# One block for the first norm and projection, own-queue loads on ScalarE, and a new order in the second mixture

### What is the reference?

```python
x = x + attn_a(layernorm(x))    # x: (2, 1024, 128), 16 heads of 8, causal
x = x + ffn(layernorm(x))       # 64 experts of width 64, 6 chosen per token, and a shared one
x = x + attn_b(layernorm(x))    # latent keys and values, scores times a decay
x = x + ffn(layernorm(x))       # the same weights as above

def attn_a(x):
    q = x @ Wq + bq
    kv_latent = gelu(x @ Wkd + bkd)
    lat = kv_latent[..., :32] + kv_latent[..., 32:]
    kv = lat @ Wku + bku
    k, v = kv[..., :128], kv[..., 128:]
    return softmax(causal(q k^T / sqrt(8))) v @ Wo + bo

def ffn(x):
    scores = sigmoid(x @ gate_w.T) + gate_bias   # best 4 of 8 groups, then the top 6
    h = silu(x @ eg_w.T) * (x @ eu_w.T)          # each expert
    return shared + sum over chosen experts of weight * (h @ ed_w.T)
```

### What was edited?

The norm's and the projection's blocks become one, `first_projection`. ScalarE issues the loads of query weights, factors and biases; SyncE issues the others. Each load has the semaphore of those that need it. GpSimd scales the query weights (VectorE did) and clears `q_stack` in eight halves of groups, four of them after that. The first of the 16 jobs starts once the first half of xnT is there, and queries go half by half (all four groups of tokens 0 to 511 first), not group by group; the values come after the second key job. In the second mixture `down(0)` moves from behind unit 6 to behind the first `pick_four`, the second `pick_four` ahead of the downs of its unit, the third one unit earlier, and VectorE weights two units more per step.

```diff
+    queries = [(0, g, k) for k in range(chunks) for g in range(NG)]
+    jobs = queries + [(1, g, k) for g in range(NG) for k in range(chunks)]
+    BY_SCALAR = range(1, 4)
...
         @block.sync
+            for k in range(chunks):
+                sp.dma_start(x[:, part(k), :], x_tiles[:, part(k), :]).then_inc(x_loaded[k], 16)
+            for n, (dst, src) in enumerate(first):
+                if n not in BY_SCALAR:
+                    sp.dma_start(dst.ap(), src).then_inc(landed[n], 16)
...
             for g in range(NG):
-                sp.wait_ge(stacked, (g + 1) * chunks)
+                sp.wait_ge(stacked, jobs.index((0, g, chunks - 1)) + 1)
+                sp.wait_ge(cleared, 2 * (g + 1))
...
         @block.tensor
+            pe.wait_ge(ident_loaded, 16)
+            for t in range(per + 1):
+                turn(t)
+            pe.wait_ge(query_scaled, 1)
+            job(0)
+            for t in range(per + 1, KT):
+                turn(t)
+            pe.wait_ge(first_loaded, needed)
+            latent(0, 0)
+            latent(0, 1)
+            job(1)
+            job(2)
+            latent(1, 0)
+            latent(1, 1)
+            for j in range(3, KEYS):
+                job(j)
+            pe.wait_ge(weight_split, 1)
+            job(KEYS)
+            job(KEYS + 1)
+            for k in range(chunks):
+                values(k)
+            for j in range(KEYS + 2, len(jobs)):
+                job(j)
...
         @block.scalar
+            for n in BY_SCALAR:
+                dst, src = first[n]
+                nc.scalar.dma_start(dst.ap(), src).then_inc(landed[n], 16)
+            act.wait_ge(preset, 1)
+            nc.scalar.activation(warm[:, :], ve[:, 1, :], ACT.Gelu)
...
         @block.vector
-            nc.vector.tensor_scalar(wq[:, :, :], w["wq"][:, :, :], QS, None, ALU.mult).then_inc(scaled, 1)
...
         @block.gpsimd
+            pool.wait_ge(query_loaded, 16)
+            nc.gpsimd.tensor_scalar(wq[:, :, :], w["wq"][:, :, :], QS, None, ALU.mult).then_inc(query_scaled, 1)
+            clear_some(4, 2 * NG)
...
# second_mixture
-    FIRST_DOWN_AT = 6
     def weighted_by(u):
-        return {AHEAD: 6, AHEAD + 1: 8, AHEAD + 2: 8}.get(u, u)
-
-    PICK_AT = {1: AHEAD + 1, 2: AHEAD + 3}
-    picks_at = {PICK_AT.get(n, QUARTERS * n + 1): n for n in range(1, PAIRS // QUARTERS)}
+        return min(u, 6 + 2 * (u - AHEAD))
+
+    picks_at = {max(QUARTERS * n + 1, AHEAD + n): n for n in range(1, PAIRS // QUARTERS)}
...
             for u in range(AHEAD):
                 gate_and_up(u)
-                if u == FIRST_DOWN_AT:
-                    down(0)
...
                 gate_and_up(u)
                 if u == AHEAD:
                     pick_four(0)
+                    down(0)
+                if u == AHEAD + 1:
+                    pick_four(1)
                 for d in range(max(1, downs_by(u - 1) + 1), downs_by(u) + 1):
                     down(d)
-                if u in picks_at:
+                if u in picks_at and u > AHEAD + 1:
                     pick_four(picks_at[u])
```

More of the change, by code:

```diff
@@ L103, in kernel_program @@
         row = lambda a: a.rearrange("(o n) -> o n", o=1)
-        first = {"ident": (ins["ident"], [P, P], F32), "factors": (ins["factors"], [P, 16], F32),
-                 "wq": (ins["wq"], [P, NG, P], F32), "qk_bias": (ins["qk_bias"], [P, 4 * NG], F32),
+        first = {"ident": (ins["ident"], [P, P], F32), "wq": (ins["wq"], [P, NG, P], F32),
+                 "factors": (ins["factors"], [P, 16], F32), "qk_bias": (ins["qk_bias"], [P, 4 * NG], F32),
                  "wkd": (ins["wkd"], [P, 2, LROWS], F32), "bkd": (ins["bkd"], [LROWS, 2], F32),
@@ L141, in kernel_program @@
                 with ExitStack() as norm:
[L142 to L147, removed]
+                    first_projection(nc, phase("norm1", norm), phase("project1", norm), w, x_tok, xnT, v_group, q_flat,
+                                     q_stack, k_stack, bank,
+                                     (ins["x"], ident_loaded, first_loaded, [(w[k], first[k][0]) for k in first],
+                                      later_loaded, [(w[k], later[k][0]) for k in later]))
             with ExitStack() as scope:
@@ L390, in clear, with first_projection @@
     return nc.gpsimd.memset(stack[:, :, :, :].rearrange("p s h t -> p (s h t)").bitcast(U32), 0)
-def project_first(nc, ph, w, xnT, v_group, q_flat, q_stack, k_stack, bank, first):
+def first_projection(nc, norm, ph, w, x, xnT, v_group, q_flat, q_stack, k_stack, bank, loads):
+    x_in, ident_loaded, first_loaded, first, later_loaded, later = loads
     chunks = T // BANK
     per = BANK // P
+    ident = w["ident"]
+    stats = norm.sb("stats", [P, KT, 6], F32)
+    mv = norm.sb("mv", [P, KT, 2], F32)
+    ve = norm.sb("ve", [P, 4, KT], F32)
+    xn = norm.sb("xn", [P, KT, C], F32)
+    warm = norm.sb("warm", [P, KT], F32)
+    (stat_ready, var_ready, preset, rstd_ready, shift_ready, turned, xnT_first, xnT_second) = norm.sem(
+        "stat_ready", "var_ready", "preset", "rstd_ready", "shift_ready", "turned", "xnT_ready", "high_ready")
+    query_loaded, factors_loaded = norm.sem("query_loaded", "factors_loaded")
+    xn_ready = [norm.sem(f"xn_ready{k}") for k in range(chunks)]
+    x_loaded = [norm.sem(f"x_loaded{k}") for k in range(chunks)]
     gelu = ph.sb("gelu", [LROWS, 2, T], F32)
@@ L408, in project_first, with some, part, columns @@
     taken = ph.sb("high_of_low_rows", [P, RING, BANK], F16)
[L409 to L413, removed]
-    factors, stacks = w["factors"], (q_flat, k_stack)
+    (query_scaled, bias_scaled, weight_high, weight_split, gelu_ps, gelu_ready, lat_ready, lat_taken, lat_split, qk_ps,
+     taken_ready, stacked, v_ps, placed, cleared) = ph.sem(
+        "query_scaled", "scaled", "weight_high", "weight_split", "gelu_ps", "gelu_ready", "lat_ready", "lat_taken",
+        "lat_split", "qk_ps", "taken_ready", "stacked", "v_ps", "placed", "cleared")
+    queries = [(0, g, k) for k in range(chunks) for g in range(NG)]
+    jobs = queries + [(1, g, k) for g in range(NG) for k in range(chunks)]
+    KEYS = len(queries)
+    factors, stacks = w["factors"], (q_flat, k_stack)
+    TURNED, RINGED = 2, 4
+    BY_SCALAR = range(1, 4)
+    landed = [ident_loaded, query_loaded, factors_loaded, factors_loaded] + [first_loaded] * (len(first) - 4)
+    needed = 16 * landed.count(first_loaded)
+    def some(k):
+        return range(per * k, per * (k + 1))
+    def part(k):
+        return slice(per * k, per * (k + 1))
     def chunk(k):
         return slice(k * BANK, (k + 1) * BANK)
+    def columns(t):
+        return slice(t % per * P, (t % per + 1) * P)
     with nc.Block() as block:
@@ L421, in _ @@
         def _(sp):
+            x_tiles = x_in.rearrange("(t p) c -> p t c", p=P)
+            for k in range(chunks):
[3 more added lines that the diff above has]
+                    sp.dma_start(dst.ap(), src).then_inc(landed[n], 16)
+            for dst, src in later[:-1]:
+                sp.dma_start(dst.ap(), src).then_inc(later_loaded, 16)
+            dst, src = later[-1]
+            for r in range(0, P, QE):
+                sp.dma_start(dst[r:r + QE, :, :], src).then_inc(later_loaded, 16)
             for g in range(NG):
-                sp.wait_ge(stacked, (g + 1) * chunks)
+                sp.wait_ge(stacked, jobs.index((0, g, chunks - 1)) + 1)
+                sp.wait_ge(cleared, 2 * (g + 1))
                 for h in range(HG):
@@ L431, in _, with turn, latent, job @@
         def _(pe):
[L432 to L439, removed]
+            def turn(t):
+                pe.wait_ge(xn_ready[t // per], t % per + 1)
+                nc.tensor.transpose(bank(TURNED + t // per)[:, columns(t)], xn[:, t, :], ident[:, :]).then_inc(turned, 1)
+            def latent(k, part):
+                if k:
+                    pe.wait_ge(xnT_second, 1)
+                nc.tensor.matmul(bank(2 * k + part)[0:LROWS, :], w["wkd"][:, part, :], xnT[:, chunk(k)],
+                                 start=True, stop=True).then_inc(gelu_ps, 1)
+            def job(j):
+                o, g, k = jobs[j]
                 if j >= RING:
@@ L443, in _ @@
                 if o == 0:
-                    last = nc.tensor.matmul(bank(4 + j % RING), wq[:, g, :], xnT[:, chunk(k)], start=True, stop=True)
-                else:
[L446 to L449, removed]
+                    pe.wait_ge(*((xnT_second, 1) if k else (xnT_first, 1)))
@@ L450, in _, with values @@
+                    last = nc.tensor.matmul(bank(RINGED + j % RING), wq[:, g, :], xnT[:, chunk(k)], start=True, stop=True)
+                else:
+                    pe.wait_ge(lat_split, k + 1)
+                    last = nc.tensor.matmul(bank(RINGED + j % RING), wku[:, g * P:(g + 1) * P], lat3[:, chunk(k)],
                                             start=True, stop=True)
                 last.then_inc(qk_ps, 1)
-            for k in range(chunks):
-                for t in range(per * k, per * (k + 1)):
```

(126 more changed lines are left out.)

### What did one profiled run look like?

One profiled execution on the slowest core, in us unless ns is written; L12 is line 12 of the kernel. 1 busy time (PEld: TensorE's weight loads), 2 busy tenths in 40 slices (PEclk: granted clock), 3 DMA queues, 4 the chain that ended last, 5 costly groups with the idle time before them and its releaser, 6 DMA issues. The chain is left out here.

```text
span 496.3 us, 7936 instructions; the slowest of 8 cores (493.1 to 496.3 us)
## 1 busy us (share of the span) xinstructions
PE 415.2 (84%) x2617; PEld 193.5 (39%) x2617; DVE 351.1 (71%) x928; ACT 309.8 (62%) x571; POOL 192.0 (39%) x226
## 2 busy tenths in 40 slices
PE   2866999899997878899999999836468878868896
PEld 1322434233343233344444444313224444436574
DVE  3599899898986648598677876556688778025674
ACT  4765896398986754755565755425416775956564
POOL 7214366024613225455555555523301010205664
PEclk9976899799999999999999999968566999997999
DMA  5335331203100064000000000000100000000000
GB/s 113 53 95 115 82 82 34 64 3 94 50 1 0 2 153 108 1 2 0 1 0 3 1 1 0 0 2 1 42 0 1 2 0 1 2 1 1 1 2 12
DMA packets 11705, 14.01 MB, mean 28 GB/s; under 512 B 2544, under 2 KB 10224, under 8 KB 11472
## 3 DMA queue, kind: packets, MB, share of 16 engines
q1 hardware_dynamic: 11664, 13.50, 11.6%
HBM read 11.75 MB, written 0.13 MB: 24 GB/s over the span
## 5 line engine op out<-in xcount | busy, mean ns | idle before, releaser
L2210 POOL TENSOR_TENSOR hl_moe<-hidden_moe,hh_moe 128x512 f16<-128x512 f32 x66 | 76.3, 1157 | 69.1 <-ACT hh_moe L1990 69.1
L1166 ACT ACTIVATE prob_attention<-ps 128x512 f32<-128x512 f32 x144 | 75.1, 603 | 23.3 <-PE ps L1114 22.9
L2012 ACT ACTIVATE act_g_moe<-ps 128x512 f32<-128x512 f32 x66 | 39.4, 597 | 57.0 <-PE ps L1669 57.0
L2145 DVE SCALAR_TENSOR_TENSOR gated_moe<-ps,act_g_moe 128x512 f32<-128x512 f32 x64 | 44.2, 691 | 28.3 <-PE ps L1669 24.9
L1089 PE MATMUL ps<-k_stack,q_stack 128*128 128x512 f16 (+1 forms) x192 | 56.1, 365 | 9.0 <-DVE half_max_attention L1259 4.4
L1259 DVE CUSTOM_DVE_ANT_0 junk_attention<-ps,w_causal 128x512 bf16<-128x512 f32 (+3 forms) x128 | 54.9, 484 | 5.1 <-PE ps L1089 4.8
L1667 PE MATMUL ps<-x_halves,wh 128*128 128x512 f16 x132 | 50.3, 381 | 4.8 <-ACT act_g_moe L2012 2.9
L1114 PE MATMUL ps<-q_stack,k_stack 128*128 128x512 f16 (+2 forms) x192 | 51.1, 343 | 1.3 <-ACT prob_attention L1166 1.0
L1668 PE MATMUL ps<-x_halves,wl 128*128 128x512 f16 x132 | 50.0, 379 | 0.0
L1669 PE MATMUL ps<-x_halves,wh 128*128 128x512 f16 x132 | 50.0, 379 | 0.0
L1589 ACT ACTIVATE prob_attention<-ps 128x512 f32<-128x512 f32 (+1 forms) x80 | 39.5, 565 | 16.8 <-PE ps L1535 16.3
(11 more groups left out here) (268 smaller groups left out, 772.8 us busy)
## 6 DMA issues: line engine op xcount, KB each, us to landing
raw_weights_attention<-in_experts SPq DMA_DIRECT2D x33, 192.0 KB, 2.9
q_stack<-q_flat SPq DMA_DIRECT2D x16, 64.0 KB, 2.0
w_k_decay<-in_k_decay SPq DMA_DIRECT2D x1, 960.0 KB, 11.9
w_b_wu<-in_b_wu SPq DMA_DIRECT2D x1, 864.0 KB, 8.4
x_tok<-in_x SPq DMA_DIRECT2D x2, 256.0 KB, 4.0
q_stack<-max_neg_attention SPq DMA_DIRECT2D x32, 1.0 KB
w_b_wq<-in_b_wq SPq DMA_DIRECT2D x1, 512.0 KB, 6.2
q_stack<-q_flat SPq DMA_DIRECT2D x2, 256.0 KB, 3.9
```

The lines of the kernel that those rows point to most:

```text
L1166: nc.scalar.activation(prob[:, n % PROBS, i, 0:width], bank(S_BANKS + t % ST_BANKS)[:, 0:width], ACT.Exp, scale=scale).then_inc(exp_done, 1)
L2145: nc.vector.scalar_tensor_tensor(out=gated[:, u % RING, :], in0=bank(UP + u % UPS)[:, 0:width], scalar=1.0 / (XS * WS), in1=act_g[:, u % R ...
L2210: nc.gpsimd.tensor_tensor(hl[:, u % RING, :], hidden[:, u % RING, :], hh[:, u % RING, :], ALU.subtract)\
```

### How fast was the old version?

| | us |
|---|---|
| median of 3 runs | 497.28 (497.07 to 498.31) |
| profiled execution, its own time | 498.04 |
| its span, slowest core | 496.3 (cores: 493.1 to 496.3) |
| busy PE / DVE / ACT / POOL over the span | 415.2 / 351.1 / 309.8 / 192.0 |
| first block, norm and projection (until attention's first matmul) | 0 to 35.5 |
| second mixture (from its first transpose) | 441.8 to 496.3 |

### What was expected?

The store chain was taken to bound the first block; in the second mixture, TensorE's wait for GpSimd, then its own matmuls. Sum: 497.28 - 0.0 (first block) - 2.7 (second mixture), about 494.6 us; range 493.0 to 496.6.

### What happened to the run time?

The kernel needs nearly the same time, 0.49% less.

| | before | after |
|---|---|---|
| median of 7 runs each, us | 497.4 | 495.9 |
| ratio of the times, 95% interval | | 0.9951 (0.9934 to 0.9969) |
| profiled execution, its own time | 498.04 | 494.23 |
| its span, slowest core | 496.3 | 492.5 |
| busy PE / DVE / ACT / POOL over the span | 415.2 / 351.1 / 309.8 / 192.0 | 411.3 / 349.1 / 308.1 / 193.5 |

The ratio stands for 2.4 us less, with an interval from 1.5 to 3.3. One execution of the changed kernel, of 541 us, in which the cores of one die were granted less clock, is left out of the ratio but counted in the median. The kernel is faster by more than 0.3%, and 494.6 us had been forecast (494.6 / 497.28 is 0.9946).

A forecast was written before the change was run, and what follows sets the result against it.

The forecast's parts named there:

- The second mixture: Second mixture's new order: moved down(0) saves about 1.1 us, earlier picks about 1.6 us; lead stays to the end, 2.7 us.
- The moved down product: Second mixture: down(0) behind the routing transposes and first picks frees TensorE's wait for GpSimd and three matmuls, about 1.1 us.
- The early picks: Second mixture: second pick before two downs, third one unit earlier; the fourth group comes about 1.6 us sooner again.
- The first block: First block: first store starts between 22.7 and 24.2 us, from 0.7 us gained to 0.8 lost; counted as 0.
- the chain of 16 stores: First block's end: SyncE's stores into q_stack set it, so it shortens only by as much as the first store starts earlier.
- five query jobs: First block: the first store waits for five jobs instead of two; 10.7 + 12.0 = 22.7 us before any load delay.
- The contention of the loads: First block: query weights share the DMA engines with x, which may delay everything by 1 to 1.5 us.
- The strongest way to a slower kernel: Query weights hold up x, stores start 2.5 us late, early picks stall TensorE as long as they save: 499.8 us.

### Why the forecast held, and where it missed

The main cause of the measured gain is the second mixture's order. With that alone the kernel took 0.9948 of the time before, with the whole change 0.9951, with the joined first block alone 1.0004. In every one of the eight cores' traces the second mixture got shorter, from 54.4 to 52.2 us in the mean. On the slowest cores TensorE's waits for GpSimd, for free banks and for the routing weights fell in it from 4.9 to 2.7 us, while its matmuls stayed the same (345, busy 42.2 and 42.0 us). The whole time was forecast at 494.6 us, a ratio of 0.9946, and came out at 0.9951. That it is this close is in part luck: within the second mixture one term was too small and the other too large, and in the first block a loss at attention's start did not show in the end.

**The second mixture was forecast at 2.7 us and gave 2.2.** The mechanism held: TensorE works off its list in order; a product that waits for GpSimd holds up the unit and the routing transposes queued behind it, and every later step starts from those. From the fourth group of picks on TensorE's waits are the same before and after (1.3 us for GpSimd at the very end and 0.6 us for the banks), so what had been won by then stayed to the end (2.19 us at the thirteenth weighted unit, 2.1 at the end of that core's trace). Both terms were mis-sized, and in opposite directions.

- The moved down product was put at 1.1 us up to the first picks; they came 1.62 us sooner. The forecast judged the wait from GpSimd's row and did not look up TensorE's own idle time, which was 1.18 us; with the three matmuls of 0.11 us each that is 1.5. With this move alone the stage took 52.8 instead of 54.4 us on the six cores that kept the full clock.
- The early picks were put at another 1.6 us and gave 0.6 on top. The forecast recounted TensorE's order at full rate as if all gaps could go. In the 10.9 us between the first picks and the fourth group's TensorE had stood for only 1.9 us in all (its busy time there was 9.04 us), the moved product now has to be done in that stretch, and the early pick brings a wait of its own: 0.51 us for VectorE to empty the banks. With the early picks alone the stage took 53.9 us, 0.5 less than before.

**The first block was forecast at 0 (from 0.7 gained to 0.8 lost) and costs about 1.0 us by itself, yet 0 in the time.** That the chain of 16 stores sets its end was right, and a run shows it: with the queries taken group by group in the changed kernel the stores began 4.4 us earlier in the mean and attention started 2.7 us earlier, at which point VectorE's end set it. That this start would stay about where it was, since the first stores wait for five query jobs in place of two, was right as well: 24.10 us against a forecast of 22.7 to 24.2. From the first half of xnT to the first store it took 12.4 us, and 12.0 had been added up; the rest of the delay is xnT's own. The cost is clearer in several executions: attention started at 34.6 us in the mean of four with the old block and at 35.6 in the mean of two with the joined one, just outside the 0.8 allowed. The forecast did not have what came next: the stages between attention's start and the second mixture made up for it. They were 1.1 us shorter with the joined block, where TensorE was granted 0.98 of its clock from 48 to 60 us instead of 0.92 to 0.94. So the whole time (1.0004, with an interval of a tenth of a per cent either way) shows no loss. That the loss came back is luck as far as the forecast goes, and its cause is open. The late start is not shown to be what brings the clock: with the queries group by group attention started earliest, at 32.8 us, and the clock from 48 to 60 us was full all the same (0.99), while the stages between took 405.1 us instead of 404.0.

**The contention of the loads was forecast at 1 to 1.5 us and is there.** The statistics of x began at 5.99 us instead of 3.83, those of its second half at 7.33 instead of 6.29, and the first half of xnT stood 1.0 us later. With the three loads put back on SyncE's queue the first half of xnT stood at 10.19 us instead of 11.68, and attention started at 34.27 instead of 35.46 us in the mean. That is about where it starts with the old block (34.6), so by this one execution the contention is the whole cost of the joined one. The page "DMA: Bandwidth & Descriptors" of the Trainium skill, section "Issuing engines are not separate DMA queues", says that transfers begun by ScalarE, SyncE or GpSimd run on the same 16 DMA engines and interleave, so that a second issuing engine saves only the time of issuing. The trace agrees: the issuing of the three took 0.43 to 0.45 us each, which SyncE was spared, while the halves of x took 5.6 us in the median from issue to landing instead of 4.0.

**The strongest way to a slower kernel**, put at 499.8 us, had x held up so that the stores start 2.5 us late; they were 0.7 us late (24.10 for 23.39 us). It had the early picks stand as long as they save; their added wait, 0.5 us in total, is a fifth of the 2.7 us by which the waits for GpSimd fell.

### What carries over to other kernels?

Where an engine works off a fixed list, look at each entry that waits for another engine and ask what stands behind it that does not need it; the gain is at most the idle time that the engine's own rows show in that stretch, less what is moved into it, so add up these waits before you count on more. Where a stage ends with a chain of issued transfers, order the work so that the first of them can go out early: one list in another order moved that chain by 4.4 us and the next stage's start by 2.7, which the merging of two blocks had not done. Then look at the whole: of those 2.7 us the spans kept 1.6 to 1.8. And a load on a queue of its own still shares the DMA engines with the load that everything waits for.

### What did the runs show of the hardware?

- A chain of stores can be bound by issuing. 16 stores of 64 KB took SyncE 10.1 us before and after, one every 0.63 us, while the DMA engines were busy for 0.37 of that time; each landed 2.0 us after its issue. A load of the start took 0.43 us to issue.
- An attention that starts 1.0 us later cost nothing in the end here, and one that starts 2.7 us earlier gained 1.6 to 1.8. TensorE was granted half its clock in much of the time from 30 to 50 us (0.60 and 0.63 in the mean on two cores of the kernel before), and how long depended on the execution and the core: the stages from attention's start to the second mixture varied from 403.6 to 406.3 us over the cores of one execution of the kernel before, with mean clocks of 0.937 and 0.928. A gain or loss of 1 us ahead of such a stretch needs several executions, or the whole time, to be judged.
- On one of the two chips two neighbouring cores ran the second mixture at a granted 0.81, 3.4 to 3.6 us longer than the other six. The kernel's time is that of the slowest core, so this hid differences of 0.5 and 1.6 us that the other six cores show plainly.
